# A decoder layer on one core: all projection weights loaded at once, the padding rows stored later

### Which function is being tuned?

```python
qkv = jnp.einsum('bnd,ed->bne', x, w_qkv)
q, k, v = jnp.split(qkv, 3, axis=-1)
q, k, v = (make_fxp(tohd(q)), make_fxp(tohd(k)), make_fxp(tohd(v)))
dots = make_fxp(jnp.einsum('bhnd,bhmd->bhnm', q, k) * scale)
attn = make_fxp(jax.nn.softmax(dots, axis=-1))
out = make_fxp(jnp.einsum('bhnm,bhmd->bhnd', attn, v))
...
scores = jnp.einsum('bhqd,bhkd->bhqk', qh, kh) + encoder_attention_mask
weights = jax.nn.softmax(scores, axis=-1)
ctx = jnp.einsum('bhqk,bhkd->bhqd', weights, vh)
```

### What does the change do?

`wnat` now holds all eight head pairs and lies in the first half of `region_k`, which is free until the keys of batch 0 are read. Head pair 0 is loaded first, head pair 1 behind the small inputs, and head pairs 2 to 7 in three loads (queries', keys' and values' weights) between the context loads. The image stores follow each other on the sync queue with no refill between them, and the ones rows (`ones_load(0)`) are written behind all four images and behind the last weight transposes. The keys of batch 0 are read behind the probe of step 6 and the last weight transposes, both halves together. The second half of the pads is stored at step 3, not step 2.

```diff
--- before.py
+++ after.py
@@ -211,7 +211,6 @@
         var_eps = sb("var_eps", [128, NT])
         std = sb("std", [128, NT])
         rstd = sb("rstd", [128, NT])
-        wnat = sb("wnat", [128, 3, D])
         wT = sb("wT", [128, 3 * 128])
         woT = sb("woT", [128, D])
         bproj_bc = sb("bproj_bc", [128, D])
@@ -301,6 +300,7 @@
         kstack = region_k[:, :].bitcast(BF16).rearrange("p (u h k) -> p u h k", u=2, h=HP)
         kparts = region_k[:, 4 * S2:7 * S2].bitcast(BF16).rearrange("p (u i k) -> p u i k", u=2, i=3)
 
+        wnat = region_k[:, 0:HP * 3 * D].rearrange("p (h c d) -> p h c d", h=HP, c=3)
         raw_2 = region_k[:, 7 * S2:7 * S2 + KFULL * D].rearrange("p (t d) -> p t d", t=KFULL)
         raw_3 = region_b[:, 0:KFULL * D].rearrange("p (t d) -> p t d", t=KFULL)
         assert KFULL * D <= S2
@@ -388,7 +388,7 @@
         small_loaded = sem("small_loaded")
         wproj_loaded = sem("wproj_loaded")
         ctx_loaded = [sem(f"ctx_loaded_{k}") for k in range(B)]
-        wnat_loaded = sem("wnat_loaded")
+        wnat_loaded = [sem("wnat_loaded_0"), sem("wnat_loaded_1"), sem("wnat_loaded_later")]
         mask_loaded = [sem("mask_loaded_0"), sem("mask_loaded_1")]
         keys_loaded = [sem("keys_loaded_even"), sem("keys_loaded_odd")]
         ones_loaded = sem("ones_loaded")
@@ -502,7 +502,7 @@
 
         x_tiles = x.rearrange("b (t p) d -> p (b t) d", p=128)
         out_tiles = out.rearrange("b (t p) d -> p (b t) d", p=128)
-        w_rows = w_qkv.rearrange("(c e) d -> e c d", c=3)
+        w_rows = w_qkv.rearrange("(c h e) d -> e h c d", c=3, h=HP)
         mask_tiles = mask.rearrange("b a (t p) k -> (b a) t p k", p=128)
         CTX_ORDER = (0, 2, 3, 1)
         ctx_home = ((raw_0, raw_0[:, KFULL, :]), (raw_2, tail_2), (raw_3, tail_3), (v_next, v_next[:, KFULL, :]))
@@ -552,7 +552,7 @@
         @block.sync
         def _(sp):
             sp.dma_start(x_in[:, :, :], x_tiles).then_inc(x_loaded, 16)
-            sp.dma_start(wnat[:, :, :], w_rows[0:128, :, :]).then_inc(wnat_loaded, 16)
+            sp.dma_start(wnat[:, 0, :, :], w_rows[:, 0, :, :]).then_inc(wnat_loaded[0], 16)
             sp.dma_start(x1[:, :, :].rearrange("p t d -> p (t d)"), w_proj).then_inc(wproj_loaded, 16)
             ctx_load(sp, CTX_ORDER[0], ctx_home[0], ctx_loaded[0])
             for a in range(2):
@@ -563,12 +563,10 @@
             sp.dma_start(bgate_bc[:, :], bgate.partition_broadcast(128)).then_inc(small_loaded, 16)
             sp.dma_start(wgate[:, :], Wgate).then_inc(small_loaded, 16)
             sp.dma_start(b3_sb[:, :], b3).then_inc(small_loaded, 16)
+            sp.dma_start(wnat[:, 1, :, :], w_rows[:, 1, :, :]).then_inc(wnat_loaded[1], 16)
             for k in range(1, B):
                 ctx_load(sp, CTX_ORDER[k], ctx_home[k], ctx_loaded[k])
-
-            def weights_load(hp):
-                sp.wait_ge(w_T, hp)
-                sp.dma_start(wnat[:, :, :], w_rows[bass.ds(hp * 128, 128), :, :]).then_inc(wnat_loaded, 16)
+                sp.dma_start(wnat[:, 2:HP, k - 1, :], w_rows[:, 2:HP, k - 1, :]).then_inc(wnat_loaded[2], 16)
 
             def image_store(k):
 
@@ -584,14 +582,11 @@
                     sp.dma_start(kstack[64 * a + SHIFT:64 * a + SROWS, u, :, :],
                                  ones.unsqueeze(1).broadcast_to([SROWS - SHIFT, HP, S2])).then_inc(ones_loaded, 16)
 
-            weights_load(1)
-            image_store(0)
+            for k in range(B):
+                image_store(k)
             sp.wait_ge(ones_made, 1)
+            sp.wait_ge(w_T, HP)
             ones_load(0)
-            for k in range(1, B):
-                weights_load(2 * k)
-                weights_load(2 * k + 1)
-                image_store(k)
             for k in range(2):
                 sp.wait_ge(kimg_written[k], 448)
             ones_load(1)
@@ -684,11 +679,13 @@
             for u in range(1, NT - 1):
                 pool.wait_ge(probe_made, u)
                 probe_load(u, 1)
-                if u in (1, 2):
+                if u in (1, 3):
                     pads_store(0, PADS // 2) if u == 1 else pads_store(PADS // 2, PADS)
-                if u in (3, 4):
+                if u == NT - 2:
+                    pool.wait_ge(w_T, HP)
                     pool.wait_ge(kimg_written[0], 224)
-                    keys_load(0, u - 3)
+                    for a in range(2):
+                        keys_load(0, a)
                 if u == NT - 3:
                     pool.wait_ge(ctx_T, 2 * 3)
                     probe_load(NT - 1, 0)
@@ -864,11 +861,11 @@
             xn_transposes(1, pair[2], (0, NT))
 
             def weights_T(hp):
-                pe.wait_ge(wnat_loaded, 16 * (hp + 1))
+                pe.wait_ge(wnat_loaded[min(hp, 2)], 48 if hp >= 2 else 16)
                 if hp == 0:
                     pe.wait_ge(wpT_made, 1)
                 for c in range(3):
-                    last = pe.transpose(pair[3][:, c * 128:(c + 1) * 128], wnat[:, c, :], ident[:, :])
+                    last = pe.transpose(pair[3][:, c * 128:(c + 1) * 128], wnat[:, hp, c, :], ident[:, :])
                 last.then_inc(w_T, 1)
 
             def project_qk(hp, c):
```

### What does the profiler show before the change?

How to read it: one execution, slowest core, us unless ns; L and a number is a source line. 1 busy time by engine, 2 the same in 40 slices (tenths; PEclk the granted TensorE clock), 3 DMA queues, 4 the chain that set the end, 5 groups by cost and what they waited for, 6 DMA issues and landing times.

```text
span 712.2 us, 13937 instructions
## 1 busy us (share of the span) xinstructions
PE 567.6 (80%) x5108; PEld 315.4 (44%) x5115; DVE 500.5 (70%) x896; ACT 474.0 (67%) x834; POOL 140.7 (20%) x215
## 2 busy tenths in 40 slices
PE   5798933896886856999988998899896894599992
PEld 3455511553554733333333333333332232599992
DVE  2679831884889897798888887788885522667662
ACT  3888842886889313787867886787674772577760
POOL 5000110000000352431115201230003106223332
PEclk9999985997999976999999999999997777599995
DMA  9530775077053822701091107200005001111113
GB/s 232 169 116 1 205 237 98 1 187 235 16 199 111 229 29 93 237 2 48 1 212 45 48 2 168 89 2 1 2 2 180 2 1 48 37 30 44 41 33 96
DMA packets 31717, 62.89 MB, mean 88 GB/s; under 512 B 4574, under 2 KB 21386, under 8 KB 31204
## 3 DMA queue, kind: packets, MB, share of 16 engines
q0 software_dynamic: 8000, 40.91, 21.2%
q1 hardware_dynamic: 22068, 20.31, 9.9%
q10 hardware_dynamic: 1584, 0.79, 0.4%
HBM read 42.29 MB, written 19.30 MB: 86 GB/s over the span
## 4 chain that ended last, share of the span: by engine, by line
PE 46%; DVE 21%; DMA 12%; ACT 9%; issue 6%; SPq 6%; POOLq 0%; POOL 0%; ACTq 0%; DVEq 0%
DVE smax L1688 12%; PE pair L1102 11%; PE pair L1077 6%; DMA wnat<-in_L_attn_w_qkv 6%; PE pair L1263 6%; SPq L578 4%; PE pair L1032 4%; PE pair L1251 3%; ACT region_p L1442 2%; PE pair L884 2%; ACT region_p L1343 2%; DVE region_p L1591 2%; PE pair L903 2%; PE pair L919 1%; PE pair L932 1%
## 5 line engine op out<-in xcount | busy, mean ns | idle before, releaser
L1688 DVE TENSOR_REDUCE smax<-pair 128x2 f32<-128x1024 f32 x192 | 225.5, 1219 | 54.2 <-PE pair L1032 53.5
L1442 ACT ACTIVATE region_p<-pair 128x1024 f32<-128x1024 f32 (+3 forms) x277 | 217.6, 811 | 68.2 <-PE pair L1077 62.8
L1561 DVE SCALAR_TENSOR_TENSOR region_p<-region_p 128x1024 int16<-128x1024 int16 (+1 forms) x56 | 67.1, 1220 | 9.4 <-ACT region_p L1329 7.9
L1102 PE MATMUL pair<-region_p 128*32 128x256 f32 (+1 forms) x832 | 70.0, 410 | 1.3 <-issue 1.0
L1102 PE MATMUL pair<-region_p,region_b 128*32 128x256 f32 (+1 forms) x832 | 66.5, 391 | 0.4 <-ACT region_p L1449 0.4
L1077 PE MATMUL pair<-region_b,region_k 59*128 59x256 bf16 (+1 forms) x416 | 54.7, 273 | 9.0 <-ACT region_p L1442 3.9
L1032 PE MATMUL pair<-region_k,region_b 56*128 56x512 bf16 (+1 forms) x256 | 44.3, 364 | 16.9 <-DVE smax L1688 15.7
L1343 ACT ACTIVATE region_p<-region_p 128x256 f32<-128x256 int16 x128 | 51.4, 411 | 0.0
L919 PE MATMUL pair<-ident,region_p 128*128 128x128 f32 x256 | 34.7, 279 | 16.2 <-DVE region_p L1594 16.2
L1263 PE MATMUL pair<-region_p 128*128 128x128 f32 x368 | 46.1, 280 | 0.0
L1263 PEld LDWEIGHTS pair<-region_p 128*128 128x128 f32 x368 | 44.2, 197 | 0.0
(11 more groups left out here) (244 smaller groups left out, 975.1 us busy)
## 6 DMA issues: line engine op xcount, KB each, us to landing
kimg<-region_k SPq DMA_DIRECT2D x56, 200.1 KB
region_k<-kimg POOLq DMA_DIRECT2D x8, 1400.9 KB, 15.0
region_b<-in_mask_Bx1xSxS_ff POOLq DMA_DIRECT2D x12, 800.5 KB, 8.5
region_p<-in_mask_Bx1xSxS_ff POOLq DMA_DIRECT2D x4, 800.5 KB, 13.1
region_k<-in_L_ffn_W POOLq DMA_DIRECT2D x3, 1024.0 KB, 9.4
xdisp<-region_x POOLq DMA_DIRECT2D x1, 2322.0 KB, 20.2
region_b<-in_ctx SPq DMA_DIRECT2D x3, 768.0 KB
xdisp<-region_x POOLq DMA_DIRECT2D x1, 2257.5 KB, 23.3
```

Of the source, the lines that this page charges most:

```text
L1102: last = pe.matmul(pair[3][32 * h:32 * h + 32, 512 + s % 2 * S:512 + (s % 2 + 1) * S], v_heads[b % 2][0:rows, t, c:c + 32], pT[0:rows, n / ...
L1442: act.activation(pT[0:rows, first // 3 % 2, k:k + size], home[0:rows, 0:size], ACT.Exp).then_inc(expt_made, 1)
L1561: return dve.scalar_tensor_tensor(out_, floor16, 0.0, floor16, ALU.is_lt, ALU.add)
L1688: last = dve.tensor_reduce(units[:, :, c // 3, c % 3], both, AX.X, ALU.max)
```

### How long did it take before?

| | |
|---|---|
| time, median of 3 (lowest to highest) | 715.03 us (709.02 to 716.03) |
| profiled execution: its time / its span | 713.96 us / 712.2 us |
| TensorE / VectorE / ScalarE / GpSimd busy | 80% / 70% / 67% / 20% |
| chain that ended last, by engine | PE 46%, DVE 21%, DMA 12%, ACT 9%, issue 6%, SP queue 6% |
| of it: waiting for `wnat` / issues of the image store | 6% / 4% |
| DMA | 62.89 MB, mean 88 GB/s |

### What was expected?

It took waits for weights reloaded behind image stores on the sync queue to bound self-attention. Gains of 28.9 us and perhaps 1 from the clock, less 0 to 4 for key reads, gave 687 us, range 681 to 696.

### Faster or slower?

Faster: a run takes 3.0% less time than it did.

The kernel before took 712.12 us (median of 4 runs, 709.02 to 716.03) and the changed one 691.06 us (690.51 to 691.58). The ratio is 0.9701, with a 95% interval of 0.9639 to 0.9764: faster by 21 us, some 3%. The profiled execution after has a span of 689.8 us, 22.4 us less than the 712.2 before.

What follows compares the result with a forecast made beforehand.

Steps and rivals of the forecast that it cites:

- The sum is 28.9 us from the two gaps, and perhaps 1 us from the clock: Self-attention, head pairs 4 and 6: removing TensorE's idle 22.63 and 6.25 us before their transposes gains 28.9 us, clock perhaps 1.
- the clock's term: First gap, self-attention: the granted clock falls to 0.61 there; removing the wait gains perhaps 1 us more.
- Moving the pads only removes traffic that nobody then waits for: First gap, self-attention: moving the second half of the pads out removes traffic nobody then waits for; no size given.
- What is added is off the chain; 0 to 4 us: Key reads before cross-attention: later issue stays off the chain of waits; sharing with masks and other keys costs 0 to 4 us.
- The step that failed: First batch's keys: issued at about 190 us, 14 us alone, ending by about 205, before their first user at about 225.
- The way to a slow end: From 200 us: key reads share engines with image 3, masks and other keys until about 248; loss 23 us, time about 709.

### Why was the prediction right, and where it was wrong?

The main cause of the outcome: in the kernel before, two refills of the projection weights were issued behind the 14 stores of a key image in the same sync queue, and TensorE stood idle for 22.63 and 6.25 us until they landed. The change loads the weights before any image is stored, and both gaps are gone. That the place of the refills is the cause is shown by the kernel before with only the order of refills and images changed: single buffer, pads and key reads as they were. It took 681.86 us (ratio 0.9639), with no wait for weights, though the DMA engines moved 222 GB/s in the stretch of the former gap. The image was not the whole of the wait, however. With the store of the pads moved away from beside it, the refill of the first gap landed in 17.7 us and not in 30.28. And in the reordered kernel the next refill, still behind the image and beside the pads, took 22.6 us and landed some 0.7 us before its use: it was issued a head pair ahead, and so it cost nothing.

- "The sum is 28.9 us from the two gaps, and perhaps 1 us from the clock": the gaps held, the clock's term was too small. The attention transposes near the end of self-attention came 30.05 us earlier. In the kernel before, the two head pairs that followed the gaps lasted 24.45 and 24.89 us from weight transposes to weight transposes, with a granted clock of 0.89 and 0.87; in the changed kernel they lasted 23.25 us each, at 1.00. That is 2.8 us in place of 1; what else than the clock is in it was not isolated. It hardly shows in the sum, since the profile of the kernel before was 1.5 us ahead at the last weight transposes before the first gap (72.09 against 73.61 us). The kernel with only the order changed, whose program is the same up to there, had them at 73.46, so this is a spread between profiles and not shown to be a price of the change.
- "Moving the pads only removes traffic that nobody then waits for": held. With the pads put back the changed kernel has the ratio 0.9697 and not 0.9701; the kernel before with the pads moved alone took 714.31 us (ratio 1.0096), because the gap of 22.63 us fell to 9.85 while the one of 6.25 rose to 20.59.
- "What is added is off the chain; 0 to 4 us": this term was mis-sized, it measured 6.8 us. The stretch from those attention transposes to the first row maxima of cross-attention grew from 44.14 to 50.90 us. The keys themselves were in time: TensorE started their first chunk at 225.8 us, as forecast. But they needed about twice the 14 us put for them: issued at 189.7 us, their second half landed at 217.5 and not at about 205. The step that failed asked only when the keys' own user needs them. The 2.8 MB, moved from 144 and 168 us to 189.7 us, made others late: the ones rows, small transfers of the sync queue into the same key buffer (VectorE waited 5.12 us for them), and the masks that stand behind the keys in the GpSimd queue (1.03 and 2.50 us). With the keys of batch 0 read at 169 us the stretch was 48.36 us, with the keys of batch 1 at 228 us and not at 204 it was 47.12 us, and with both 45.37 us. So it is the bytes ahead of and beside a transfer that make it late, and either set of keys did so. With both moved, 1.2 us of the loss and a wait of 2.47 us for the ones rows are left; these stand there behind the last image store, which lands some 12.5 us later.
- The way to a slow end (the key reads crowd the engines after the gaps, 709 us) was the right mechanism with too large a price. It let the whole traffic end before cross-attention starts, but only the masks and the ones rows have to.

So 30.05 - 6.76 = 23.3 us had reached cross-attention, and the span fell by 22.4 us. The 0.9 us between lie in cross-attention and the experts, in single profiles that differ by more than that; it stays open. The time, 691.06 us, lies between the 687 forecast and the upper bound of 696. That it is so near is in part luck. The gain forecast was 28 us, from 715.03 to 687; the gain measured side by side was 21.1 us, from 712.12, and the lower median of the kernel before hid 2.9 us of the miss.

### What carries over to other kernels?

Read the queue in program order: a small load that the compute waits for, issued behind a bulk store, waits for the store, and for what other queues move meanwhile: 17.7 us behind 2.8 MB here, and 30.28 with 2.3 MB of another queue beside them. Putting it ahead can cost two moved lines and no memory. Look then at how long before its use each load is issued and how long it takes; 0.7 us is no margin. Here the larger buffer gained 3.0%; the order alone measured 3.6% (the two intervals overlap), and it left the key reads early. When a load is deferred because its place is still in use, ask not only when its own reader needs it, but which transfers that others wait for will be issued behind and beside it at the new time.

### What did the runs show of the hardware that was not expected?

- A full set of DMA engines is no sign of a wait: with 0.79 of their time busy and 222 GB/s the compute lost nothing, and with 0.81 and 205 GB/s it lost 22.63 us. What differed was how long before its use the load was issued: the refill under way took 22.6 us in the one case, issued 23.3 us before its use, and 30.28 us in the other, issued 7.7 us before TensorE fell idle.
- The four loads of ones rows (75.0 KB each), the last of them issued by 191.9 us, had all landed only at 219.1 us while key, mask and probe reads filled the engines, though they were issued from another queue. The Trainium skill, "DMA: Bandwidth & Descriptors", section "Issuing engines are not separate DMA queues", says that transfers run on the same 16 DMA engines and interleave whichever engine issued them; this trace agrees.
- Bytes moved beside a bulk store return at almost the same price elsewhere: the 2.3 MB of pads cost 12.8 us of TensorE's idle time beside image 1 and 14.3 us beside image 2.
